# First expert loop with the tiles of batches 0 and 1 first, and attention's first steps between its pairs

**Trace summary.** How to read it: one execution, slowest core, us unless ns; L and a number is a source line. 1 busy time by engine, 2 the same in 40 slices (tenths; PEclk the granted TensorE clock), 3 DMA queues, 4 the chain that set the end, 5 groups by cost and what they waited for, 6 DMA issues and landing times.

```text
span 470.0 us, 11971 instructions
## 1 busy us (share of the span) xinstructions
PE 416.6 (89%) x3692; PEld 291.0 (62%) x3693; DVE 346.9 (74%) x1291; ACT 288.8 (61%) x591; POOL 256.9 (55%) x355
## 2 busy tenths in 40 slices
PE   7999999999999677888898988796798699999975
PEld 7654677878786334555565665554486567878634
DVE  5883768888886485888888797756497748888863
ACT  1395786776764347787685877645565446776630
POOL 8684643444643565377574856647526628555530
PEclk9997999999999999999898999979999879999995
DMA  7910126445532100001000001101211211221045
GB/s 232 325 58 24 33 51 235 158 135 196 180 126 92 28 24 24 19 13 31 13 24 19 13 24 36 36 13 47 52 41 41 64 45 46 61 62 47 29 135 163
DMA packets 26001, 35.18 MB, mean 75 GB/s; under 512 B 4297, under 2 KB 18689, under 8 KB 24802
## 3 DMA queue, kind: packets, MB, share of 16 engines
q1 hardware_dynamic: 21010, 24.68, 16.0%
q0 software_dynamic: 4944, 9.90, 7.6%
HBM read 15.45 MB, written 18.30 MB: 72 GB/s over the span
## 4 chain that ended last, share of the span: by engine, by line
PE 61%; DVE 14%; issue 7%; ACT 6%; POOL 6%; DMA 3%; SPq 1%; another core or an unknown queue 1%; DVEq 0%; POOLq 0%; ACTq 0%
PE bank L861 13%; PE bank L880 12%; PE bank L870 6%; DVE mx L1985 4%; PE bank L1696 2%; ACT early L1544 2%; PE bank L2322 2%; DMA early<-y_scratch 2%; PE bank L1739 2%; PE bank L1832 2%; PE bank L1757 2%; ACT wide L1536 2%; PE bank L2213 2%; PE bank L1718 2%; PE bank L1727 1%
## 5 line engine op out<-in xcount | busy, mean ns | idle before, releaser
L880 PEld LDWEIGHTS bank<-w2c,hT 128*128 128x128 f32 x624 | 78.1, 198 | 23.0 <-issue 21.5
L880 PE MATMUL bank<-w2c,hT 128*128 x624 | 79.4, 282 | 4.1 <-ACT hT L717 3.8
L861 PE MATMUL bank<-w1s,xT 128*128 x156 | 75.8, 608 | 1.2 <-issue 0.6
L1985 DVE TENSOR_REDUCE mx<-bank 128x4 f32<-128x1024 f32 (+1 forms) x48 | 58.5, 1220 | 16.5 <-PE bank L1727 16.5
L1544 ACT ACTIVATE early<-bank 128x768 f32<-128x768 f32 x64 | 52.0, 814 | 26.6 <-PE bank L1747 25.9
L717 ACT COPY hT<-bank 128x1024 f32<-128x1024 f32 (+1 forms) x40 | 39.5, 989 | 41.2 <-PE bank L870 41.2
L1214 DVE BATCH_NORM_STATS2 st<-wide 128x6 f32<-128x512 f32 x78 | 50.1, 683 | 18.8 <-ACT wide L711 13.9
L496 POOL DMA_INDIRECT xgw<-xn_scratch,slot_u x39 | 37.3, 956 | 48.6 <-PE bank L850 39.3
L465 POOL DMA_INDIRECT y_scratch<-yo,dest_u x39 | 39.0, 999 | 35.9 <-PE bank L870 11.8
L441 POOL DMA_INDIRECT xr_scratch<-row_buf,hi_i x32 | 32.2, 1005 | 31.7 <-PE bank L1747 18.9
L711 ACT ACTIVATE wide<-bank 128x1024 f32<-128x1024 f32 (+1 forms) x40 | 40.1, 1002 | 10.3 <-PE bank L861 9.3
(11 more groups left out here) (360 smaller groups left out, 930.6 us busy)
## 6 DMA issues: line engine op xcount, KB each, us to landing
xr_scratch<-row_buf SPq DMA_DIRECT2D x8, 1032.0 KB
xgw<-xr_scratch SPq DMA_DIRECT2D x39, 64.5 KB
y_scratch<-yo SPq DMA_DIRECT2D x19, 128.0 KB
w1s<-in_L_ffn_W_dram SPq DMA_DIRECT2D x1, 2048.0 KB, 10.9
early<-y_scratch SPq DMA_DIRECT2D x8, 256.0 KB, 3.8
xn_scratch<-row_buf SPq DMA_DIRECT2D x1, 1024.0 KB
out_dram<-xs SPq DMA_DIRECT2D x8, 128.0 KB, 2.6
row_buf<-row_buf SPq DMA_DIRECT2D x6, 128.0 KB
```

Of the source, the lines that this page charges most:

```text
L861: last = pe.matmul(bank[h_at[u] + j][:], xT[:, u, j, :], w1s[:, bass.ds(e * FF, FF)], start=True, stop=True)
L880: last = pe.matmul(o[:, j * DIM:(j + 1) * DIM], hT[:, u, j, c * P:(c + 1) * P], w2c[:, bass.ds(e * (FC * DIM) + c * DIM, DIM)], start=(c = ...
L1985: dve.tensor_reduce(mx[:, c:c + 2 * per].rearrange("p (a q) -> p q a", q=2), quad[:, low:low + 2, :].rearrange("p q (a e) -> p q a e", a=p ...
```

**Starting point.**

| | before |
|---|---|
| time, median of 3 runs | 471.43 us (468.34 to 474.05) |
| profiled execution, time and span | 471.83 us, 470.0 us |
| TensorE matmul busy | 416.6 us (89%) |
| VectorE busy | 346.9 us (74%) |
| ScalarE busy | 288.8 us (61%) |
| GpSimd busy | 256.9 us (55%) |
| chain that ended last | TensorE 61%, VectorE 14%, issue 7%, ScalarE 6%, GpSimd 6%, DMA 3% |

**Reference program.**

```python
def reference(x, Wq, Wk, Wv, Wo, lq1, lk1, lq2, lk2, Wr, br, W1, b1, g1, be1, W2, b2, g2, be2):
    x = x + 0.5 * ffn(layernorm(x))
    x = x + attn(layernorm(x))
    return x + 0.5 * ffn(layernorm(x))

def ffn(x):                                    # E = 8, K = 2, D = 128, F = 512
    xt = x.reshape(-1, D)
    probs, idx = top_k(softmax(xt @ Wr + br), 2)
    probs = probs / probs.sum(-1, keepdims=True)
    h = layernorm(relu(einsum('td,edf->etf', xt, W1) + b1)) * g1 + be1
    y = layernorm(relu(einsum('etf,efd->etd', h, W2) + b2)) * g2 + be2
    gate = (one_hot(idx, E) * probs[..., None]).sum(1)
    return einsum('te,etd->td', gate, y)

def attn(x):                                   # 8 heads of two halves, 8 wide
    q, k, v = x @ Wq.T * 8 ** -0.5, x @ Wk.T, x @ Wv.T
    a = softmax(q k^T + causal)                # 16 maps of 256 x 256 for each batch
    o = (a[first halves] - lam * a[second halves]) @ v
    o = o * rsqrt(mean(o * o) + EPS) * (1 - LAMBDA_INIT)
    return o @ Wo.T
```

**Modification.** Rows of batches 0 and 1 get tiles of their own, which come first: the ranks are offset by 16 counts (eight experts, twice) instead of eight, so the first tiles hold the rows of these batches, filled up by later rows of the same expert, and the rest follows. FIRST_TILES is 15, BESIDE is 8: after 8 pairs all rows of batches 0 and 1 are stored. GpSimd gathers them between its gathers for pairs 14 to 19. In pairs 8 to 19 (m = n - BESIDE = 0 to 11) each engine has a `between` and a `behind` with steps of attention or with the shared bias, all through PSUM bank 4. Turns 0 and 1 are replaced by `first_turn`, which does B of batch 0 and the rest of A of batch 1; the placing of late pairs and the products that kept TensorE busy there are gone. GpSimd gathers batches 2 and 3 when all pairs are stored, before turn 2.

```diff
+FIRST = 2
+FIRST_TT = FIRST * SEQ // P
+FIRST_TILES = TOPK * FIRST * SEQ // P + NE - 1
+BESIDE = (FIRST_TILES + 1) // 2
...
 # GpSimd, first loop (was: gather_pair for all p, then late_rows)
+            for p in range(BESIDE + 2):
+                gather_pair(p)
+            pool.wait_ge(S["gsum"], 1)
+            pool.wait_ge(S["yst0"], 8 * BESIDE)
+            pool.wait_ge(S["yst1"], 8 * BESIDE)
+            gather_rows(pool, 0, (0,))
+            gather_pair(BESIDE + 2)
+            gather_rows(pool, 0, (1,))
+            gather_pair(BESIDE + 3)
+            root(pool, 0)
+            gather_pair(BESIDE + 4)
+            gather_rows(pool, 1, (0,))
+            gather_pair(BESIDE + 5)
+            gather_rows(pool, 1, (1,))
+            gather_pair(BESIDE + 6)
+            gather_pair(BESIDE + 7)
+            root(pool, 1)
...
 # TensorE, first loop
+                turn_h(n, u, k)
+                if kx:
+                    turn_x(n + 2, i + 1, u, kx)
+                if beside:
+                    between(n - BESIDE)
+                if kh:
+                    hidden(n + 1, 1 - u, e[2:2 + kh])
+                second(n, u, e[0:k])
+                if beside:
+                    behind(n - BESIDE)
+            def between(m):
+                if m in (0, 1):
+                    shared_bias(2 * m)
+                if m == 2:
+                    pe.wait_ge(s_ld_a, 80)
+                    pe.wait_ge(S["be2a"], 4)
+                    turn_weights(pe, BESIDE_BANK)
+                if m == 6:
+                    project(pe, 0, 0, BESIDE_BANK)
+                if m == 9:
+                    pe.wait_ge(A["kTc"], 1)
+                    turn8(pe, q6, 0, BESIDE_BANK).then_inc(A["qTp"], 1)
+                if m == 10:
+                    pe.wait_ge(A["kTc"], 2)
+                    turn8(pe, q6, 1, BESIDE_BANK).then_inc(A["qTp"], 1)
+                if m == 11:
+                    pe.wait_ge(A["qTc"], 2)
+                    turn_norm(pe, 1, BESIDE_BANK)
+            def behind(m):
+                if m in (0, 1):
+                    shared_bias(2 * m + 1)
+                if m == 5:
+                    pe.wait_ge(A["wTc"], 1)
+                    turn_norm(pe, 0, BESIDE_BANK)
+                if m == 6:
+                    pe.wait_ge(A["vc"], 1)
+                    project(pe, 0, 1, BESIDE_BANK)
+                if m == 8:
+                    pe.wait_ge(A["kcopy"], 1)
+                    pe.wait_ge(A["vc"], 2)
+                    turn8(pe, k6, 0, BESIDE_BANK).then_inc(A["kTp"], 1)
+                if m == 9:
+                    pe.wait_ge(A["qTc"], 1)
+                    turn8(pe, k6, 1, BESIDE_BANK).then_inc(A["kTp"], 1)
             def shared_bias(q):
+                if first and q:
+                    pe.wait_ge(S["be2a"], q)
+                at = BESIDE_BANK if first else bank[BE2_BANKS[q]][:]
+                pe.matmul(at, gsT[:], be2x[:, 4 * q:4 * q + 4, :], start=True, stop=True).then_inc(S["be2"], 1)
...
 # VectorE, first loop: between stands before stats1 of the next pair, behind after y_norm
+            def between(m):
+                if m in (1, 2):
+                    add_bias(2 * m - 1)
+                if m == 4:
+                    steps["early_combine"](0, 1)
+                    steps["statistics"](0)
+                if m == 5:
+                    steps["norm"](0)
+                if m == 7:
+                    steps["split"](0, 0)
+                if m == 8:
+                    steps["pieces"](0)
+                if m == 10:
+                    steps["norm"](1)
+            def behind(m):
+                if m in (0, 1):
+                    add_bias(2 * m)
+                if m == 3:
+                    dve.wait_ge(S["be2a"], 4)
+                    steps["early_combine"](0, 0)
+                if m == 7:
+                    steps["split"](0, 1)
+                    steps["early_combine"](1, 0)
+                if m == 8:
+                    steps["early_combine"](1, 1)
+                    steps["statistics"](1)
...
 # VectorE, order of the tiles (was six steps to rank[:], with eight counts)
+            step(dve.tensor_scalar(rows16_i, bank[4][:, 0:2 * NE], float(P - 1), None, ALU.add))
+            step(dve.tensor_scalar(rows16_i, rows16_i, 64 * TT * P - P, None, ALU.bitwise_and))
+            step(dve.tensor_copy(rows16, rows16_i))
+            step.begin(dve.tensor_tensor(eq[:], ranks, rows16[:, None, 0:NE].to_broadcast(all_rows), ALU.is_ge))
+            step(dve.tensor_tensor(tri16, weigh16, rows16[:, None, :].to_broadcast([P, 2 * NE, 2 * NE]), ALU.mult))
+            step(dve.tensor_reduce(offsets, tri16, X, ALU.add))
+            step.begin(dve.tensor_tensor(eq[:], eq[:], offsets[:, None, NE:2 * NE].to_broadcast(all_rows), ALU.mult))
+            step(dve.tensor_tensor(rank[:], ranks, offsets[:, None, 0:NE].to_broadcast(all_rows), ALU.add))
+            step(dve.tensor_tensor(rank[:], rank[:], eq[:], ALU.add))
...
 # TensorE, in place of turns 0 and 1
+            def first_turn():
+                E = sems["f1"]
+                batch_scores(0, 0, False)
+                pe.wait_ge(E["ya"], PAIRS - 1)
+                project(pe, 1, 0, bank[7])
+                project(pe, 1, 1, bank[2])
+                pe.wait_ge(E["ya"], PAIRS)
+                batch_scores(0, 1, False)
+                batch_scores(0, 2, False)
+                batch_scores(0, 3, False)
+                batch_scores(0, 4, False)
+                pe.wait_ge(A["kcopy"], 2)
+                pe.wait_ge(A["vc"], 4)
+                turn8(pe, k6, 0, bank[2][:]).then_inc(A["kTp"], 1)
+                turn8(pe, q6, 0, bank[0][:]).then_inc(A["qTp"], 1)
+                turn8(pe, k6, 1, bank[1][:]).then_inc(A["kTp"], 1)
+                batch_scores(0, 5, False)
 # VectorE, in place of turns 0 and 1
+            row_max(0, 0)
+            split(1, 0)
+            row_max(0, 1)
+            split(1, 1)
+            row_max(0, 2)
+            pieces(1)
+            row_max(0, 3)
+            row_max(0, 4)
+            row_max(0, 5)
+            max_parts(0)
...
 # GpSimd, before turn 2
+            pool.wait_ge(S["yst0"], 8 * PAIRS)
+            pool.wait_ge(S["yst1"], 8 * PAIRS)
+            gather_rows(pool, 2, (0,))
+            gather_rows(pool, 2, (1,))
+            pool.wait_ge(S["xnst"], EMPTIED)
+            row_numbers(pool, 1).then_inc(F["base"], 1)
+            pool.wait_ge(S["be2a"], 4)
+            combine(2)
+            gather_rows(pool, 3, (0,))
+            gather_rows(pool, 3, (1,))
```

More of the change, by code:

```diff
@@ L513, in moe_gpsimd, with gather_pair @@
                       allow_small_or_imprecise_dtypes=True).then_inc(F["base"], 1)
-            for p in range(PAIRS - 4):
+            def gather_pair(p):
                 pool.wait_ge(S["xTp"], p + 3)
@@ new lines, in root, with gather_rows @@
+        def root(pool, t):
+            pool.wait_ge(A["var"], t + 1)
+            pool.tensor_tensor(ars[:], ave[:], neg_half[:, 0:2], ALU.pow).then_inc(A["rs"], 1)
+        def gather_rows(pool, b, ks):
+            S = sems["f1"]
+            if ks[0] == 0 and b >= 2:
+                pool.wait_ge(S[f"yld{b % 2}"], landed(b) - ROWS)
+            if ks[0] == 0 and b >= YRING:
+                pool.wait_ge(S["comb"], b - YRING + 1)
+            if ks[0] == 1:
+                pool.wait_ge(S[f"yld{b % 2}"], landed(b) - ROWS // 2)
+            for k in ks:
+                for t in (2 * b, 2 * b + 1):
+                    token_rows(pool, b, t, k)
@@ L814, in moe_scalar @@
             left = [min(2, max(0, SLOT_TILES - 2 * p)) for p in range(PAIRS + 2)]
[L815 to L820, removed]
+            for n in range(loop_end, PAIRS):
+                body(n, n % 2, kx=left[n + 2], kh=left[n + 1], k=left[n], beside=first)
             finish(PAIRS - 2, (PAIRS - 2) % 2, left[PAIRS - 2])
@@ L914, in moe_tensor @@
                               skip_group_check=(t > 0))
-                for t in range(TT):
-                    last = pe.matmul(bank[4][:, 0:NE], ones16[:], picked[:, t, :], start=(t == 0), stop=(t == TT - 1))
+                for t in range(FIRST_TT):
+                    pe.matmul(bank[4][:, 0:2 * NE].rearrange("p (a b) -> p a b", a=2), ones16[:],
+                              picked[:, t:t + 1, :].to_broadcast([P, 2, NE]), start=(t == 0), stop=False, skip_group_check=True)
+                for t in range(FIRST_TT, TT):
+                    last = pe.matmul(bank[4][:, NE:2 * NE], ones16[:], picked[:, t, :], start=False, stop=(t == TT - 1), skip_group_check=True)
                 last.then_inc(S["rankp"], 1)
@@ L944, in body @@
                     turn_x(n + 2, i + 1, u, kx)
+                if beside:
+                    between(n - BESIDE)
                 if kh:
                     hidden(n + 1, 1 - u, e[2:2 + kh])
-                if first and isinstance(n, int) and n >= LATE:
-                    late_turned(n - LATE)
                 second(n, u, e[0:k])
[L951 to L959, removed]
```

(64 more changed lines are left out.)

423 lines of the change are left out of this document (210 added, 213 removed).

**Effect.** The edit cost 1.7% of the run time.

The changed kernel takes 478.28 us (median; 474.29 to 484.77) against 469.89 us for the kernel before (467.17 to 474.05), timed beside each other: ratio 1.0166 with a 95% interval of 1.0121 to 1.0212, so slower by 1.2 to 2.1%. The medians are over all executions, the ratio over the fast ones alone, without a slow one of 484.77 us. The profiled execution took 478.17 us, with a span of 476.0.

What follows compares the result with a forecast made beforehand. TensorE was taken to bound the first loop, and short steps of batches 0 and 1 plus GpSimd's gathers the stretch behind it. Terms: -14 saved, +7 work, +9 waits, +1 ordering, sum +3, so 474 us; range 464 to 483.

Steps and rivals of the forecast that it cites:

- the waits added in the loop, 9 us: First loop: TensorE waits for VectorE to empty the one bank and for its split of batch 0, 9 us in all.
- the hand-over of the shared bank: First loop: each bias product waits until VectorE has emptied the bank, 1.5 to 2 us for each of four.
- VectorE's split: First loop: TensorE waits for VectorE's split of batch 0, 2 to 3 us.
- The loop's added work, 7 us net: TensorE in the first loop: bias products, transposes, weights, norms and projections add 9 us; late placing and one bias product go.
- the wait for the longer ordering of tiles, 1 us: The longer ordering of tiles adds 1 us.
- 14 us saved: Behind the loop: batch 2's projection comes about 29 us after it, not 43.1; gathers start 7 us after the last transposes.
- The strongest other side, 467 or 464 us if the hand-overs hide: Hand-overs hidden behind the pair's work cost 2 us, not 9: 467 us; 464 if ordering hides and GpSimd's chain shortens too.

**Why the forecast came near the time and still missed a cause.**

The forecast was 474 us, 3 us over the kernel before; measured were 478.28 us, 8.4 us over the 469.89 of the kernel before. The direction of every term was right. That the time came so near is luck in part: a cost of the change was not among the terms, some of the named waits were smaller than forecast, and the second mixture won back some 3 us of the lag, which no term had.

**The main cause of the outcome.** The stretch from pair 8 to pair 19 of the first loop grew by 20.9 us (51.7 to 72.6), and the turns saved behind it gave back only 11.5 (43.3 to 31.8). The larger part of the growth is the steps of attention and the bias products on TensorE, VectorE and ScalarE, with their waits: with all of them moved behind the loop, and the gathers left in it, these pairs took 60.1 us, 12.5 less; with the gathers of batches 0 and 1 made at pairs 2 to 4 instead, and the steps left, they took 68.3, still 16.6 more than before. Half of the growth (24.3 us for 13.8) lies in pairs 8 to 11, where the four bias products are. The smaller part comes from GpSimd: the change puts the gathers of batches 0 and 1 between those of the pairs, so that up to six indirect gathers run back to back. The kernel before with nothing but eight unused gathers in the same places took 59.6 us for these pairs, 7.9 more, and 477.4 us in all (1.0108 of the kernel before). The same eight gathers, one behind each pair's two, left the loop at 52.9 us and the kernel at 471.8 (0.9961). So the gathers are worth between 4.3 us (72.6 - 68.3, taken out of the changed loop) and 8.4 (60.1 - 51.7, left in it alone), and the steps the rest. The split isn't additive. With the bias products taken out, or spread one to a pair, the hand-over waits vanished, ScalarE's unnamed waits at the runs of gathers grew from 5.8 us to 12.0 and 9.8, and the kernel still took 477.3 and 477.8 us. The steps' place between the pairs is better than one in series behind them, which cost 29.1 us there (60.9 from the last transposes to batch 2's projection, against 31.8).

**The step that failed: the waits added in the loop, 9 us, put down to the hand-over of the shared bank (1.5 to 2 us for each of four bias products) and to VectorE's split (2 to 3 us).** TensorE's waits in the loop came to 11.3 us, so the sum was near, but these two places had less than half of it. The first bias product waits for nothing; the hand-overs of the other three measured 1.8, 0.5 and 1.8 us, 4.1 in all, and the split 0.6. VectorE was said to be crowded (82% busy before); from 100 to 120 us it fell to 47% (9.44 of 20 us), since it too waited. A part of what filled the gap was the late start of ScalarE and VectorE on TensorE's results while gathers ran in a row: 5.8 us of such waits of ScalarE in the changed kernel, and 10.9 us in the kernel before with the unused gathers. GpSimd was costed behind the loop alone; in the loop, where it was busy for 8.79 of 20 us before, its gathers were put at nothing, without a reason.

**The loop's added work, 7 us net, and the wait for the longer ordering of tiles, 1 us.** The work was right: the added products and transposes are busy for 10.1 us and those that went were for 2.5, so 7.6 net. Not in the sum were some 2 us by which the old instructions ran longer at the lower clock. Pair 8 starts 0.8 us later than before, but with the same ordering it started anywhere from 88.93 to 90.46 in other kernels, so the ordering's cost isn't shown.

**Behind the loop, 14 us saved.** The chain was right: from batch 2's first gather to its root 18.8 us (forecast 18.7), and from there to the projection 3.2 (forecast 3). The mis-sized term is the start of that gather, 9.8 us after the last transposes and not 7: the last rows are normed by VectorE and ScalarE one behind the other, are stored at 169.95 and land 1.5 us later. So 11.5 us were saved by the profiled executions; the same stretch took 46.5 us, not 43.3, in the kernel before with straight code for pairs 8 to 15, whose turns are the same, so the saving is known to some 3 us only. Putting the root of batch 2 ahead of batch 3's gathers brought its projection 3.2 us forward, and the next batch's by only 0.6: the kernel took 479.4 us.

**The strongest other side, 467 or 464 us if the hand-overs hide.** They can be hidden: spread one to a pair, they cost no wait. The time did not follow (477.8 us): the loop became only 3.3 us shorter, as the waits at the gathers grew, and that was lost again in the second mixture.

**Ruled out.** Straight code for pairs 8 to 15 in place of a loop, in the kernel before: 469.84 us, ratio 0.9983.

**Open.** Why a run of gathers makes other engines see TensorE's results late. The records show TensorE's instruction ended and the waiting engine idle, for up to 6.2 us, and name no releaser. Whether the signal, the fetching of instructions or something else is held back, no run here tells. The kernel with the unused gathers in runs also made GpSimd wait for stores and for earlier gathers, the one with them spread didn't, and no run parts that from the closeness. A kernel with the change's steps and its gathers spread one to a pair wasn't run.

**What to carry to other kernels.**

An engine that is half idle isn't free (here GpSimd, 8.79 of 20 us busy, whose added gathers cost the loop 4 to 8 us): look not only at its busy share but at what its instructions do in a row, and test the added ones alone in the kernel before, unused, in their new places. Spread indirect gathers over the loop, with a pause between the runs, rather than put one batch's between two pairs' gathers (0.9961 against 1.0108, in the kernel before). Mind what stands ahead of them in the engine's order: one operation that waits, as GpSimd's root of batch 0 did here for 6.4 us, can bunch up all that follows. Where a wait is taken away and the total doesn't follow, look for the wait that grew, and name it before the next change.

**What the runs showed of the hardware.**

While GpSimd issues four to six indirect gathers one behind the other (0.95 us each, 0.30 between them), ScalarE, VectorE and GpSimd's own next gather were found to start late on results of TensorE. In most cases ScalarE's copy started 0.9 to 1.8 us after the last gather of the run. Three of the clearest are the copy at 109.04 after a run that ended at 107.57, in the kernel with the steps behind the loop; at 111.00 after 109.49 without the bias products; at 108.36 after 106.79 in the kernel before with the unused gathers. In the changed kernel itself one of the two waits ended within the run (131.94) and the other 2.1 us behind it (135.60 after 133.54), so the end of the run isn't a strict rule. The run of four from 110.64 to 115.32 held ScalarE's copy for 1.2 us (116.45, with the transposes ended at 115.24 by the records), and runs of three with pauses of 1.3 us for 0.3 to 0.4 (106.93 after 106.53). The kernel before has the same sight elsewhere: at 338.82 ScalarE starts after 1.96 us for "remote", behind four scatters of GpSimd from 333.11 to 337.94.

The Trainium skill (Perfetto Trace Analysis, "DMA Instruction — SWDGE (GPSIMD)") says that such an instruction's recorded end is that of writing its descriptors and not that of the transfer. The trace agrees: the gather at 173.85 is on record for 1.30 us, and the chain of waits has it landing 2.91 us after its start.

The Trainium skill (SBUF — State Buffer, "SBUF: two separate sides") describes a lock between GpSimd and VectorE on a port that they share, held by some kinds of VectorE instructions, under which GpSimd's descriptors come late. The trace doesn't show it here: in the kernel with the steps behind the loop, the gathers of the run of six from 100.38 to 107.57 kept to 0.94 and 0.95 us each, and VectorE had nothing running from 104.29 to 106.42, while ScalarE's copy waited.

TensorE's clock fell behind these waits: in the kernel before with the unused gathers the granted clock was 0.91 from 100 to 120 us, and sixteen matmuls, behind 3.11 us in which TensorE was idle, took 3.64 us where 1.95 at the higher of the two levels, 2.4 GHz. With the gathers spread it stayed at 1.00.
